# A bidirectional state-space layer stack: layer norm begun a step earlier, relu + log1p summed by accumulating transfers, 12 shared tiles on two buffers

### What is the reference?

```python
def _ssm(x, dbc_w, dtp_w, dtp_b, A_log, Dp):
    A = -jnp.exp(A_log)
    dbc = jnp.einsum('bld,ed->ble', x, dbc_w)
    delta, Bm, Cm = jnp.split(dbc, [DT_RANK, DT_RANK + D_STATE], axis=-1)
    delta = jax.nn.softplus(jnp.einsum('blr,dr->bld', delta, dtp_w) + dtp_b)
    dA = jnp.exp(delta[..., None] * A)
    dBu = delta[..., None] * Bm[:, :, None, :] * x[..., None]

    def step(h, inputs):
        dA_t, dBu_t, C_t = inputs
        h = dA_t * h + dBu_t
        y = jnp.einsum('bdn,bn->bd', h, C_t)
        return (h, y)
    ...
    return y + x * Dp

def _block(x, p):
    skip = x
    xn = (x - mu) / jnp.sqrt(var + LN_EPS) * ln_g + ln_b
    xp = jnp.einsum('bld,ed->ble', xn, pw) + pb
    z = jax.nn.silu(xp)
    xf = jax.nn.softplus(jnp.einsum('bld,ed->ble', xp, cfw) + cfb)
    x1 = _ssm(xf, dbcw, dtpw, dtpb, alog, dp)
    xr = xp[:, ::-1, :]
    xb = jax.nn.softplus(jnp.einsum('bld,ed->ble', xr, cbw) + cbb)
    x2 = _ssm(xb, dbcw, dtpw, dtpb, alog, dp)[:, ::-1, :]
    return x1 * z + x2 * z + skip
```

### What does the change do?

- The mean, the centring and the square for step n + 2 begin in the last three slots of step n (slots -3 to -1 of the preparation), where all of the preparation for step n + 2 stood inside step n + 1 before, and the rest of the preparation moves to other slots.
- The four sums relu + log1p of a step are made by transfers that GpSimd issues and that accumulate into xs or delta; the waits ahead of them stand before the slot's product, and whoever reads xs or delta waits for the transfer.
- 12 tiles are shared instead of 8; `v_sb` has two buffers, dA three instead of four.

The diff, cut to its core (the names `xs_ready` and `delta_ready` become two semaphores each, `vb_loaded` too; the other engines' loops get the same `if more > 1` branch; in `run_layers` `more` counts the steps still to come):

```diff
-    NDA, NR, NC = 4, 8, 4
+    NDA, NR, NC, NV = 3, 8, 4, 2
-    SHARED = (9, 19, 23, 29, 35, 45, 55, 59)
-    B_AHEAD, V_AHEAD = 5, 6
-    LAG, HELD = 5, 2
+    SHARED = (7, 11, 15, 21, 25, 29, 35, 39, 45, 49, 57, 61)
+    B_AHEAD, V_AHEAD = 7, 6
+    LAG, HELD = 5, -6
     FIRST = 6
+    EARLY = 10
     PARTS = 6
     PE_TURNS = (0, 1, 3, 4)
     ACT_TURNED = (0, 1, 3, 5)
@@ -51,22 +53,22 @@
     DIR_OF = (1, 0)
-    MEAN_AT, CENTRE_AT, SQUARE_AT = (3, 4), (8, 10), (7, 10)
-    VAR_AT, RSTD_AT, NORM_AT = (9, 11), (11, 15), (9, 16)
-    PROJ_AT, XP_AT = (15, 15, 19, 19), (16, 16, 19, 19)
-    CONV_AT = ((22, 23, 25, 27), (29, 31, 33, 35))
-    CONV_OUT_AT = ((21, 23, 28, 29), (29, 30, 33, 34))
-    XS_LOG_AT, XS_AT = ((31, 32), (35, 35)), (35, 39)
-    DBC_AT, DBC_OUT_AT = ((37, 39), (47, 49)), ((37, 39), (47, 48))
-    DTP_AT, DTP_OUT_AT = ((41, 41, 41, 42), (49, 51, 51, 51)), ((40, 41, 42, 42), (50, 50, 52, 52))
-    HI_AT, REST_AT, MID_AT, PARTS_AT = (40, 49), (44, 53), (45, 57), (47, 55)
-    DELTA_LOG_AT, DELTA_AT, U_AT = ((43, 47), (55, 55)), (47, 55), (47, 57)
-    DIAG_AT, A_STEP_AT = 49, 53
-    GATE_AT = 37
-    LOADX_AT = 50
-    W_AT = 55
-    SKIPS = ((13, 9), (51, 55))
+    MEAN_AT, CENTRE_AT, SQUARE_AT = (-3, -3), (-2, 1), (-1, 1)
+    VAR_AT, RSTD_AT, NORM_AT = (1, 5), (7, 7), (5, 7)
+    PROJ_AT, XP_AT = (9, 11, 11, 15), (9, 10, 15, 19)
+    CONV_AT = ((19, 21, 23, 25), (25, 25, 29, 31))
+    CONV_OUT_AT = ((19, 23, 24, 24), (27, 27, 30, 30))
+    XS_LOG_AT, XS_AT = ((24, 25), (31, 32)), (28, 34)
+    DBC_AT, DBC_OUT_AT = ((32, 36), (41, 43)), ((35, 37), (44, 44))
+    DTP_AT, DTP_OUT_AT = ((36, 37, 39, 39), (46, 49, 51, 52)), ((37, 38, 40, 40), (46, 51, 51, 51))
+    HI_AT, REST_AT, MID_AT, PARTS_AT = (39, 44), (41, 52), (41, 54), (43, 53)
+    DELTA_LOG_AT, DELTA_AT, U_AT = ((40, 40), (52, 55)), (43, 54), (53, 58)
+    DIAG_AT, A_STEP_AT = 14, 14
+    GATE_AT = 34
+    LOADX_AT = 54
+    W_AT = 53
+    SKIPS = ((17, 18), (59, 57))
     FINISH = 2
...
-        v_sb = sb("v", [P, T])
+        v_sb = [sb(f"v{i}", [P, T]) for i in range(NV)]
+        assert len(SHARED) % NV == 0
...
+        DA = {}
+        for k in range(TILES):
+            if k not in SHARED:
+                DA[k] = len(DA) % NDA
+        if DA[max(DA)] == DA[min(DA)]:
+            DA[max(DA)] = (DA[max(DA)] + 1) % NDA
+        def da_of(k):
+            return DA[k]
+        def da_gap(k):
+            return next(g for g in range(1, TILES + 1) if DA.get((k - g) % TILES) == DA[k])
...
-                sp.wait_ge(h_ready, tiles(it, max((SHARED[i - 1] + 1) if i else (SHARED[-1] + 1 - TILES), -SEED)))
-                sp.dma_start(v_sb[:], c_rows[s, d, n:n + 1, :].to_broadcast([P, T])).then_inc(vb_loaded, 16)
+                sp.wait_ge(h_ready, tiles(it, max((SHARED[i - NV] + 1) if i >= NV else (SHARED[i - NV] + 1 - TILES), -SEED)))
+                sp.dma_start(v_sb[i % NV][:], c_rows[s, d, n:n + 1, :].to_broadcast([P, T])).then_inc(vb_loaded[i % NV], 16)
...
-                    sp.wait_ge(delta_ready, (n - 1) * 2 + 1)
+                    sp.wait_ge(delta_ready[0], n * 16)
...
-                pool.wait_ge(vb_loaded, others(it, k + 1) * 16)
-                nc.gpsimd.tensor_tensor(v_sb[:], u_of(d, s)[:, c, :], v_sb[:], ALU.mult).then_inc(vp_ready, 1)
+                i = SHARED.index(k)
+                v = v_sb[i % NV][:]
+                pool.wait_ge(vb_loaded[i % NV], it * (16 * len(SHARED) // NV) + 16 * (i // NV + 1))
+                nc.gpsimd.tensor_tensor(v, u_of(d, s)[:, c, :], v, ALU.mult).then_inc(vp_ready, 1)
...
                     if k == XS_AT[j]:
-                        pool.wait_ge(ln_done, n * CHAINS + (conv_chain[j] + 1))
-                        pool.wait_ge(conv_out, n * (2 * FILLS) + (j + 1) * FILLS)
-                        nc.gpsimd.tensor_tensor(xs_of(d, s)[:], xs_of(d, s)[:], scratch[j][:],
-                                                ALU.add).then_inc(xs_ready, 1)
+                        pool.dma_start(xs_of(d, s)[:], scratch[j][:], accum_op=ALU.add).then_inc(xs_ready[j], 16)
                     if k == DELTA_AT[j]:
-                        pool.wait_ge(ln_done, n * CHAINS + (delta_chain[j] + 1))
-                        pool.wait_ge(dtp_out, n * (2 * FILLS) + (j + 1) * FILLS)
-                        nc.gpsimd.tensor_tensor(delta_of(d, s)[:], delta_of(d, s)[:], scratch[j][:],
-                                                ALU.add).then_inc(delta_ready, 1)
+                        pool.dma_start(delta_of(d, s)[:], scratch[j][:], accum_op=ALU.add).then_inc(delta_ready[j], 16)
                     if k == U_AT[j]:
-                        pool.wait_ge(delta_ready, n * 2 + (j + 1))
+                        pool.wait_ge(xs_ready[j], n * 16 + 16)
+                        pool.wait_ge(delta_ready[j], n * 16 + 16)
...
+            def before_sums(k, n):
+                for j in range(DIRS):
+                    if k == XS_AT[j]:
+                        pool.wait_ge(ln_done, n * CHAINS + (conv_chain[j] + 1))
+                        pool.wait_ge(conv_out, n * (2 * FILLS) + (j + 1) * FILLS)
+                    if k == DELTA_AT[j]:
+                        pool.wait_ge(ln_done, n * CHAINS + (delta_chain[j] + 1))
+                        pool.wait_ge(dtp_out, n * (2 * FILLS) + (j + 1) * FILLS)
+            def first_prepare(k, n, s):
+                if k in XS_AT or k in DELTA_AT:
+                    before_sums(k, n)
+                    q = (*XS_AT, *DELTA_AT).index(k)
+                    nc.gpsimd.memset(mark[:, q:q + 1], 0.0)
+                prepare(k, n, s)
...
+                    if more:
+                        before_sums(k, it + 1)
                     product(it, k, s)
...
                         prepare(k, it + 1, 1 - s)
+                    if more > 1:
+                        prepare(k - TILES, it + 2, s)
...
-                    act.wait_ge(delta_ready, it * 2 + 2)
+                    for j in range(DIRS):
+                        act.wait_ge(delta_ready[j], it * 16 + 16)
 
                 if k in SHARED:
                     act.wait_ge(h_ready, tiles(it, k - 1))
                     to = bv[k % 2]
                 else:
-                    act.wait_ge(h_ready, tiles(it, k + 1 - NDA))
-                    to = dA[k % NDA]
+                    act.wait_ge(h_ready, tiles(it, k + 1 - da_gap(k)))
+                    to = dA[da_of(k)]
...
```

More of the change, by code:

```diff
@@ L141, in conv_seq_kernel @@
         eps = sb("eps", [P, 1])
+        mark = sb("mark", [P, 5])
         c_rows = nc.dram_tensor("c_rows", (2, DIRS, BC, T), F32, kind="Internal").ap()
@@ L175, in conv_seq_kernel @@
         gate_ready = sem("gate_ready")
-        xs_ready = sem("xs_ready")
+        xs_ready = [sem(f"xs_ready{j}") for j in range(DIRS)]
         dbc_ready = sem("dbc_ready")
@@ L184, in conv_seq_kernel @@
         parts_ready = sem("parts_ready")
-        delta_ready = sem("delta_ready")
+        delta_ready = [sem(f"delta_ready{j}") for j in range(DIRS)]
         u_ready = sem("u_ready")
@@ L201, in conv_seq_kernel @@
         c_loaded = [sem(f"c_loaded{i}") for i in range(NC)]
-        vb_loaded = sem("vb_loaded")
+        vb_loaded = [sem(f"vb_loaded{i}") for i in range(NV)]
         vp_ready = sem("vp_ready")
@@ L240, in turn @@
             def turn(it, b, s, more, next_weights=no_weights):
-                slots(it, s, first, TILES, more > 0, next_weights)
+                slots(it, s, first, TILES, more, next_weights)
                 if more:
-                    slots(it + 1, 1 - s, 0, first, more > 1, no_weights, b)
+                    slots(it + 1, 1 - s, 0, first, more - 1, no_weights, b)
                 else:
@@ L248, in run_layers @@
             load_raw(0)
-            for k in range(alone):
+            for k in range(-EARLY, alone):
                 prepare(k, 0, 0)
@@ L255, in run_layers @@
                 prepare(k, 0, 0)
+            for k in range(-EARLY, FIRST - first):
+                prepare(k, 1, 1)
             begin()
-            slots(0, 0, 0, first, True, no_weights)
+            slots(0, 0, 0, first, 2, no_weights)
             with e.Fori(0, LAYERS - 1) as layer:
@@ L422, in slots @@
                         prepare(k, it + 1, 1 - s)
+                    if more > 1:
+                        prepare(k - TILES, it + 2, s)
             def tail(it, s, b):
                 pool.wait_ge(gated, it * DT + DT)
-                nc.gpsimd.memset(v_sb[:, 0:1], 0.0)
+                nc.gpsimd.memset(mark[:, 4:5], 0.0)
                 finish(it, s, b)
@@ L430, in begin @@
                 pool.wait_ge(primed, 16 * NB)
-            run_layers(nothing, slots, prepare, begin, tail, nothing, pool)
+            run_layers(nothing, slots, first_prepare, begin, tail, nothing, pool)
         @block.scalar
@@ L562, in prepare @@
                             act.wait_ge(dtp_ready, n * (2 * FILLS) + (j * FILLS + i + 1))
-                            act.wait_ge(xs_ready, n * 2 + (j + 1))
```

(20 more changed lines are left out.)

### What did one profiled run look like?

The page is one execution under the profiler, slowest core; times in us unless marked ns, Lnnn a source line. Parts: engine busy times, 40 slices in busy tenths (PEclk is TensorE's granted clock), DMA queues, the critical chain, the costliest instruction groups (busy, mean ns, idle before and its releaser), DMA issues.

```text
span 21097.6 us, 191673 instructions
## 1 busy us (share of the span) xinstructions
PE 18408.8 (87%) x45506; PEld 7540.0 (36%) x46368; DVE 20038.9 (95%) x11904; ACT 11624.8 (55%) x12409; POOL 19962.6 (95%) x8174
## 2 busy tenths in 40 slices
PE   8888888888888888888888888888888888888888
PEld 3333333333333333333333333333333333333333
DVE  7999999999999999999999999999999999999999
ACT  5555555555555555555555555555555555555554
POOL 8999999999999999999999999999999999999998
PEclk9999999999999999999999999999999999999999
DMA  5555555555555555555555555555555555555555
GB/s 170 184 186 185 187 179 190 183 184 186 181 186 186 183 187 183 188 181 186 185 186 186 181 189 183 185 186 182 187 184 182 187 184 188 181 186 186 184 186 175
DMA packets 1101818, 3886.20 MB, mean 184 GB/s; under 512 B 147584, under 2 KB 158336, under 8 KB 1100416
## 3 DMA queue, kind: packets, MB, share of 16 engines
q1 hardware_dynamic: 1023616, 3733.38, 50.5%
q0 software_dynamic: 26112, 100.67, 2.7%
q10 hardware_dynamic: 50688, 36.88, 0.7%
HBM read 3744.62 MB, written 134.22 MB: 184 GB/s over the span
## 4 chain that ended last, share of the span: by engine, by line
issue 34%; DVE 20%; PE 19%; POOL 17%; ACT 4%; DMA 4%; DVEq 1%; ACTq 1%; POOLq 0%; SPq 0%
DVE ring L818 13%; PE y L676 11%; POOL ring L356 10%; DVE bv L802 6%; DMA c<-c_rows 4%; PE bv L666 3%; PE bank L694 3%; POOL delta L396 3%; ACT dA L507 2%; POOL parts L386 1%; PE bank L741 1%; DVE w L832 1%; POOL u L404 1%; POOL v L364 1%; POOL dbc L381 1%
## 5 line engine op out<-in xcount | busy, mean ns | idle before, releaser
L356 POOL TENSOR_TENSOR ring<-ring,c 128x1024 f32<-128x1024 f32 x6144 | 14327.9, 2372 | 209.8 <-DVE ring L818 200.8
L676 PE MATMUL y<-ring,ident 128*128 128x512 f32 x24576 | 11798.1, 608 | 620.3 <-POOL ring L356 526.8
L818 DVE TENSOR_TENSOR_SCAN ring<-dA,bv 128x1024 f32<-128x1024 f32 x5376 | 12021.6, 2271 | 100.2
L507 ACT ACTIVATE dA<-delta,a_step 128x1024 f32<-128x1024 f32 x5376 | 6022.4, 1146 | 2834.1 <-DVE ring L818 2238.9
L802 DVE TENSOR_TENSOR bv<-u,bv 128x1024 f32<-128x1024 f32 x5376 | 6332.4, 1214 | 844.7 <-POOL u L404 416.8
L676 PEld LDWEIGHTS y<-ring,ident 128*128 128x128 f32 x24576 | 4759.9, 195 | 4967.1 <-issue 3536.8
L666 PE MATMUL bv<-parts,select 128*128 128x512 bf16 x9890 | 3111.5, 390 | 1915.7 <-DVE ring L818 1856.0
L666 PEld LDWEIGHTS bv<-parts,select 128*128 128x128 bf16 x10752 | 729.5, 99 | 5732.1 <-DVE ring L818 5122.7
L507 ACT ACTIVATE bv<-delta,a_step 128x1024 f32<-128x1024 f32 x768 | 859.5, 1119 | 2426.8 <-DVE ring L818 2289.4
L364 POOL TENSOR_TENSOR v<-u,v 128x1024 f32<-128x1024 f32 x768 | 1812.3, 2360 | 124.6 <-DMA v<-c_rows 123.3
L818 DVE TENSOR_TENSOR_SCAN ring<-bv,v 128x1024 f32<-128x1024 f32 x768 | 1739.3, 2265 | 24.3 <-ACT bv L507 24.1
(11 more groups left out here) (65 smaller groups left out, 10686.0 us busy)
## 6 DMA issues: line engine op xcount, KB each, us to landing
c<-c_rows SPq DMA_DIRECT2D x6144, 512.0 KB, 4.5
v<-c_rows SPq DMA_DIRECT2D x768, 512.0 KB, 5.0
out_dram<-z POOLq DMA_DIRECT2D x96, 1024.0 KB, 11.9
pre<-out_dram SPq DMA_DIRECT2D x88, 1024.0 KB, 5.2
c_rows<-dbc ACTq DMA_DIRECT2D x192, 128.0 KB, 1.9
pre<-in_x_dram SPq DMA_DIRECT2D x8, 1024.0 KB, 5.0
out_dram<-in_x_dram SPq DMA_DIRECT2D x8, 1024.0 KB, 15.9
raw_w<-in_L_conv_proj_w_dram ACTq DMA_DIRECT2D x12, 256.0 KB, 5.3
```

What stands on the lines that cost most here:

```text
L356: nc.gpsimd.tensor_tensor(ring[k % NR][:], ring[k % NR][:], c_sb[k % NC][:], ALU.mult).then_inc(p_ready, 1)
L507: nc.scalar.activation(to[:], delta_of(d, s)[:, c, :], ACT.Exp, scale=a_step[s][:, c, n:n + 1]).then_inc(da_ready, 1)
L676: mm = pe.matmul(y[:, half(h)], ident[:], ring[k % NR][:, half(h)], start=(k % HALF_TILES == 0), stop=(k % HALF_TILES == HALF_TILES - 1), ...
L818: nc.vector.tensor_tensor_scan(h, a, b, 0.0, ALU.mult, ALU.add).then_inc(h_ready, 1)
```

### How long did it take before?

| what | value |
|---|---|
| time, median of 3 runs | 21095.15 us (21092.2 to 21105.62) |
| the profiled execution's own time, and its span | 21099.31 us, 21097.6 us |
| granted TensorE clock, mean | 0.979 of full speed |
| PE busy | 18408.8 us (87%) |
| DVE busy | 20038.9 us (95%) |
| ACT busy | 11624.8 us (55%) |
| POOL busy | 19962.6 us (95%) |
| DMA engines, mean busy share in the 40 slices | 5 tenths |

### What did the forecast say?

VectorE and GpSimd were taken to bind each step together: VectorE's 203.8 us busy plus 9.5 us idle make 213.3 us, times 96 steps 20,480 us, range 20,200 to 20,900 us.

### Did it help?

Faster: a run takes 2.5% less time than it did.

The changed kernel takes 20572.01 us (median of 4 runs, 20552.47 to 20582.55); the kernel before takes 21100.39 us beside it. The ratio is 0.9747, 95% interval 0.973 to 0.9764: 2.5% faster. Divided by 96 steps, 219.8 us became 214.3 us.

The account below looks back on a forecast made before the run.

Parts of the forecast that it names:

- two level engines: In each step VectorE (208.7 us) and GpSimd (207.9 us) bind together; both come down by nearly 5 us and stay level.
- VectorE's busy time: Per step, four of 56 multiplications from PSUM at 1.21 us leave, 4.9 us; 208.7 us becomes 203.8 us.
- GpSimd's busy time: Per step, loses sums of 18.1 us, gains products of 9.4 us and issues of 4.0 us; 207.9 becomes 203.2 us.
- The issue of a transfer: On GpSimd, four issues of accumulating transfers a step at about 1.0 us each, 4.0 us.
- Idle time: Waits of the two binding engines for each other or for a fill: from 11 to about 9.5 us a step.
- GpSimd's wait for rstd: Before the normalisation, 7.7 us a step waiting for ScalarE; should mostly go with the layer norm begun a step ahead.
- VectorE's wait for u: VectorE's idle for u, 68.0 us in 20 steps; less surely cured, as u waits for a transfer, one slot later.
- The fear of latency: Accumulating transfers land 11.9 us after issue, about 13 us allowed; late delta sum could give 21,340 us; slower: 0.10.

### Why was the prediction right, and where it was not?

**The outcome.** 20,480 us was forecast, 20,200 to 20,900 us as the range, and 20572.01 us was measured. The direction, and the account of two level engines that both have to be unloaded, were borne out; how the idle time shrinks was not, as told below. That the total still came within 0.5% of the forecast is in part luck: VectorE's busy time was 1.1 us a step above the forecast, its idle time 0.2 us below. The main cause is that the four sums relu + log1p left GpSimd, which let four more multiplications by B leave VectorE: with the sums put back on GpSimd alone the kernel took 21307.26 us (GpSimd busy for 98%, VectorE waiting 7.1 us a step for it), with eight shared tiles in place of twelve alone 21041.81 us, and with both undone 21368.42 us. With the other undone the transfers bring 3.4 us a step and the twelve tiles 0.6 us; together they bring 8.3 us. Against the kernel before, 5.5 us a step are gained, because the new slots and buffers alone cost 2.8 us. The earlier layer norm is needed too: with layer norm and projection at their old slots, and nearly all the rest of the change kept, only 2.0 of the 5.5 us are left (20909.77 us).

**GpSimd's busy time**: forecast 203.2 us a step, measured 202.7 us. The issue of a transfer was put at 1.0 us from the length of its bar; from start to start it takes 0.61 us, and leaving the four sums out spared GpSimd 3.2 us of busy time a step, 0.8 us for each.

**VectorE's busy time**: forecast to fall by 4.9 us, from four multiplications of 1.21 us; it fell by 3.8 us (19673.9 against 20038.9 us over 96 steps). This is the term that was mis-sized: a multiplication that is taken away does not take its whole length with it. In VectorE's timeline of the changed kernel:

```profile
10001.10 1.23 DVE L850 TENSOR_TENSOR bv<-u,bv 128x1024 f32<-128x1024 f32 x1 [1.38 <-PE bv L709]
10002.46 2.29 DVE L866 TENSOR_TENSOR_SCAN ring<-dA,bv 128x1024 f32<-128x1024 f32 x1
10004.67 2.27 DVE L866 TENSOR_TENSOR_SCAN ring<-bv,v 128x1024 f32<-128x1024 f32 x1
10006.85 2.34 DVE L850 TENSOR_TENSOR bv<-u,bv 128x1024 f32<-128x1024 f32 x2
10009.09 4.46 DVE L866 TENSOR_TENSOR_SCAN ring<-dA,bv 128x1024 f32<-128x1024 f32 x2
10013.46 2.34 DVE L850 TENSOR_TENSOR bv<-u,bv 128x1024 f32<-128x1024 f32 x2
```

A pair of tiles with two multiplications takes 6.61 us (10006.85 to 10013.46), a pair with one shared tile 5.75 us (10001.10 to 10006.85), so a shared tile saves 0.86 us and not 1.21. Bars overlap: two multiplications take 2.24 us, 1.12 us each. And a lone multiplication is followed at once by the scan that reads it, which starts 1.36 us after it. The bar of the multiplication, 1.23 us, ends 0.13 us before the scan, and this gap counts as idle. So four times 0.86 us is 3.4 us of time, and four times 0.99 us is 4.0 us of busy time, near the 3.8 us measured. That the scan's need of the result makes the gap is likely, but no run tried it.

**Idle time**: VectorE's was forecast to go from 11 to 9.5 us a step, measured 9.3 us, but by another way than was told. The forecast let GpSimd's wait for rstd (the reciprocal deviation that ScalarE hands it for the normalisation) go, because the layer norm begins a step earlier, and left VectorE's wait for u in doubt. The wait for rstd went, from 157.1 to 37.4 us in the windows of 20 steps from 8000 us on, 7.9 to 1.9 us a step (the forecast wrote 7.7), but not by the earlier layer norm alone: with that kept and eight shared tiles it was still 6.7 us a step over the whole run, and with twelve shared tiles and the layer norm at its old slots 3.6 us. And a shorter wait of GpSimd is not by itself a shorter step. It was VectorE's wait for u that went: 68.0 us in the window before, none after, 3.4 us a step. With the sums put back on GpSimd it came back, 146.4 us over the run in 96 waits, where the changed kernel has one of 12.9 us; so it went because GpSimd is no longer behind at the end of a step. Part of it came back at VectorE's gating (y times z), which now waits 1.6 us a step for TensorE's sum y where it was 0.6 us. VectorE's waits of the changed kernel in the window (us in total, times, longest):

```profile
DVE bv L850 <- PE bv L709: 67.1, 92, 1.4
DVE z L872 <- PE y L719: 31.5, 41, 2.0
DVE bv L850 <- issue: 14.9, 7, 2.4
DVE ring L866 <- ACT dA L547: 7.2, 2, 3.6
```

**What the earlier layer norm is for.** The forecast saw its worth in GpSimd's wait. With layer norm and projection at their old slots the kernel took 20909.77 us, 3.5 us a step more, and the wait that grew most was VectorE's for the B rows that TensorE spreads, 3.5 to 8.0 us. TensorE works in order, and between those rows it does the fills, groups of matmuls of the next step's preparation that each write one PSUM bank. With 14 fills a step moved from odd into even slots (a slot is the place of one tile; VectorE takes an even one and the odd one behind it as a pair) the kernel took 22092.4 us, 15.8 us a step more: this wait was 12.3 us, and a new one of 7.3 us for ScalarE's dA in the shared tiles came beside it, as ScalarE's readings of the fills had moved too. So a bad order of the fills costs more than the whole measured gain, and the forecast did not name TensorE's order among its reasons. But the new slots bring nothing by themselves: with both other parts undone the kernel was 1.2% slower than before.

**The fear of latency**: the transfers land 8.4 to 12.2 us after their issue, as the 11.9 us of the one that was there let expect, and four tiles of slack, 13.4 us, nearly cover it. GpSimd waited once for a landing before u (8.1 us in the whole run), and ScalarE waited 0.9 us a step for the last delta before its dA (89.4 us, 92 times), which VectorE did not feel. With the sums left out altogether the kernel took 20578.85 us, no less.

Of VectorE's remaining idle time, 8.1 us a step in the window, the waits name 6.3 us (broadcast of B 3.4, y 1.6, 0.7 with no releaser that the profile shows, dA 0.4, others 0.3). The other 1.7 us are about the gaps of 0.13 us behind the lone multiplications: twelve a step make 1.6 us. In the kernel before eight make 1.0 us, and 1.0 us of its idle time in the window has no wait named either.

What stays open: three dA tiles for four, two v buffers for one, and the earlier loads into v (seven slots ahead for five) were not tried alone. Nor were the transfers or the twelve tiles tried in the old slots.

### What carries over to other kernels?

Where two engines are level, work has to leave both: find for the one an agent that has room (here the transfer engines, for a plain addition whose result is wanted only four tiles later), and let it take over work of the other. Where an engine in order serves the one that binds, put its large pieces behind the request with the longest pause after it: here a fill of 1.7 us cost VectorE nothing in the odd slot that was shown and 1.3 us in the even one, and 0.6 us on average over the 14 that were moved (12.3 less 3.5 us a step). And size what an instruction is worth from start to start of what surrounds it, not from the length of its bar.

### What did the runs show of the hardware?

- An accumulating transfer of 1 MB from SBUF to SBUF took GpSimd 0.61 us from start to start and landed in 8.4 to 12.2 us (the medians of the four), while the loads of C, 512 KB each, landed in 4.6 us, against 4.4 us with the four transfers left out and 4.5 us before. The software queue's share of the DMA engines' time rose to 12.5%, from 2.7%. The Trainium skill, "DMA: Bandwidth & Descriptors", section "SWDGE vs HWDGE vs iDMA", states that transfers of the two kinds feed different queues inside a DMA engine, which takes them in turn. The nearly unchanged landing of C agrees with that, but no run here tested the order of the queues.
- The bars of GpSimd's products grew from 2.37 to 2.55 us on average (the mean of the two windows) while their pace, 2.31 us from start to start, did not change; with the sums back as additions they were 2.36 us again. In the timeline of the changed kernel the bar of an issue is 0.3 us longer than its pace (0.90 and 0.61 us), and the bars behind it stay that much longer (2.69 us at 10007.82) until the engine has stood idle (4.68 us for two at 10018.15). A longer mean on this engine is not a slower engine.
- A multiplication of VectorE that was followed at once by the scan that reads it left a gap of 0.13 us behind its bar; followed by another multiplication it left none.
